# Row maxima of causal attention: split in bf16 parts by VectorE and turned once, instead of three rounds through TensorE and ScalarE

## The diff under test

The copy of `MX` to three fp32 images by ScalarE, the three rounds of fp32 transposes with the subtraction of the earlier parts (`LESS`) by TensorE, and the three ScalarE copies of each group are replaced. VectorE now splits a group's maxima itself, after the last `maxima` of the group: a cast to bf16, a subtraction, a cast, a subtraction, each waiting for the one before. All four read and write SBUF only; each handles 128x16 elements. TensorE then turns the three bf16 parts with two matmuls, and ScalarE copies them to `MR` once. `LESS` and its three small GpSimd operations in the setup go.

```diff
@@ -149,9 +149,8 @@
         KSUM = PRT[:, 1536:2048].rearrange("p (h d) -> p h d", d=16)
         PX = PRT[:, 0:2 * 3 * S].rearrange("p (a n) -> p a n", a=2)
         MX = sb("MX", [P, 2, 2, 2 * GP])
-        MXR = sb("MXR", [P, 2, 3, 2 * GP])
+        MXR = sb("MXR", [P, 2, 3, 2 * GP], BF16)
         MR = sb("MR", [P, 2, 2 * P], BF16)
-        LESS = sb("LESS", [P, 6 * GP], BF16)
         mx = sb("mx", [P, 4, 2])
         rden = sb("rden", [P, 2, 4])
 
@@ -497,9 +496,6 @@
             own(pool.memset(QSR[0][0:64, 1].bitcast(F32), 0.0))
             pool.memset(QSR[1][0:64, 1].bitcast(F32), 0.0).then_inc(ev("zero"), 1)
             const(pool.memset(MR[:], 0.0))
-            own(pool.memset(LESS[:], 0.0))
-            own(pool.tensor_scalar(LESS[:, 8:], identb[:, PART:PART + 16], -1.0, 1.0, ALU.mult, ALU.mult))
-            const(pool.tensor_tensor(LESS[:, 16:], LESS[:, 16:], identb[:, PART:PART + 8], ALU.subtract))
 
 
             pool.memset(dtw[0:3 * 2 * NS, :], 0.0).then_inc(ev("sel"), 1)
@@ -713,13 +709,9 @@
                                          ACT.Exp, scale=A2[:, k, i:i + 1])
                 ins.then_inc(ev("da"), 1)
 
-            def max_parts(g, j):
-
-                if j == 0:
-                    act.wait_ge(ev("mx"), GP * (g + 1))
-                    act.activation(MXR[:], MX[:, g % 2].unsqueeze(2).broadcast_to([P, 2, 3, 2 * GP]), ACT.Copy
-                                   ).then_inc(ev("mr"), 1)
-                act.wait_ge(ev("t_mm"), 3 * g + j + 1)
+            def max_parts(g):
+
+                act.wait_ge(ev("t_mm"), g + 1)
                 act.activation(MR[PART:PART + 6 * GP, g % 2, :], bank[O_BANK][PART:PART + 6 * GP, 0:S], ACT.Copy).then_inc(ev("mr"), 1)
 
             def exponentials(s, kt):
@@ -779,21 +771,17 @@
                     g = (s + 1) // GP
                     turnover = s % GP == GP - 1 and 0 < g < NGRP
                     if s == 0:
-                        max_parts(0, 0)
+                        max_parts(0)
                     if turnover:
-                        max_parts(g, 0)
+                        max_parts(g)
                     elif 2 <= s < 28 and s % 2 == 0:
                         heads_out(s // 2 - 1)
                     if first_of_slot and m + 1 < 2 * NS:
                         decay(m + 1)
                     first_of_slot = False
                     if s == 0:
-                        max_parts(0, 1)
-                        max_parts(0, 2)
                         act.wait_ge(ev("parts0"), 16 * 6)
                         act.wait_ge(ev("k_parts"), 16 * 6)
-                    if turnover:
-                        max_parts(g, 1)
                     if s >= 0:
                         for kt in range(2):
                             exponentials(s, kt)
@@ -801,8 +789,6 @@
                         heads_out(s // 2 - 1)
                     if s == 29:
                         att_rounds(EARLY[3:])
-                    if turnover:
-                        max_parts(g, 2)
                 if m == 29:
                     act.wait_ge(ev("scales"), 3)
                     att_rounds(EARLY[:3])
@@ -1139,15 +1125,24 @@
             def maxima(n):
 
                 u, g = n % GP, n // GP
-                if u == 0 and g >= 2:
-                    dve.wait_ge(ev("mr"), 4 * (g - 2) + 1)
                 dve.wait_ge(ev("s_mm"), 2 * n + 1)
                 full, part = SCORE_BANKS[n in (1, 3)]
                 dve.tensor_reduce(MX[:, g % 2, 1, 2 * u:2 * u + 2], bank[full][:].rearrange("p (j k) -> p j k", j=2),
                                   AX.X, ALU.max, negate=True)
                 dve.wait_ge(ev("s_mm"), 2 * n + 2)
-                dve.tensor_reduce(MX[:, g % 2, 0, 2 * u:2 * u + 2], bank[part][:, 0:2 * P].rearrange("p (j k) -> p j k", j=2),
-                                  AX.X, ALU.max, negate=True).then_inc(ev("mx"), 1)
+                ins = dve.tensor_reduce(MX[:, g % 2, 0, 2 * u:2 * u + 2],
+                                        bank[part][:, 0:2 * P].rearrange("p (j k) -> p j k", j=2), AX.X, ALU.max, negate=True)
+                if u < GP - 1:
+                    ins.then_inc(ev("mx"), 1)
+                    return
+
+                own(ins)
+                if g:
+                    dve.wait_ge(ev("t_mm"), g)
+                own(dve.tensor_copy(MXR[:, :, 0, :], MX[:, g % 2]))
+                own(dve.tensor_tensor(MX[:, g % 2], MX[:, g % 2], MXR[:, :, 0, :], ALU.subtract))
+                own(dve.tensor_copy(MXR[:, :, 1, :], MX[:, g % 2]))
+                dve.tensor_tensor(MXR[:, :, 2, :], MX[:, g % 2], MXR[:, :, 1, :], ALU.subtract).then_inc(ev("mx"), 1)
 
             def scan(m):
                 dve.wait_ge(ev("dbu"), m + 1)
@@ -1530,21 +1525,19 @@
                 mm(part[:, 0:2 * P].rearrange("p (j k) -> p j k", j=2), identb[:],
                    causal[:].unsqueeze(1).broadcast_to([P, 2, P]), False, True).then_inc(ev("s_mm"), 1)
 
-            def max_rows(g, j):
-
-                pe.wait_ge(ev("mr"), 4 * g + j + 1)
+            def max_rows(g):
+
+                pe.wait_ge(ev("mx"), GP * (g + 1))
                 for qt in range(2):
-                    ins = mm(bank[O_BANK][PART:PART + 6 * GP, qt * P:(qt + 1) * P], MXR[:, qt].rearrange("p r n -> p (r n)"), identf[:],
-                             qt == 0, qt == 1 and j == 0)
-                if j:
-                    ins = mm(bank[O_BANK][PART:PART + 6 * GP, 0:S], LESS[:], MR[:, g % 2, :], False, True)
+                    ins = mm(bank[O_BANK][PART:PART + 6 * GP, qt * P:(qt + 1) * P],
+                             MXR[:, qt].rearrange("p r n -> p (r n)"), identb[:], qt == 0, qt == 1)
                 ins.then_inc(ev("t_mm"), 1)
 
             def scores_t(s):
 
                 g, t, w, u, r = s // GP, s % GP, s // GP % 2, s % 2, s // 2 % 4
                 if t == 0:
-                    pe.wait_ge(ev("mr"), 4 * g + 4)
+                    pe.wait_ge(ev("mr"), g + 1)
                 if s:
                     pe.wait_ge(ev("exp0"), 2 * s - 1)
                 mm(bank[KT0_BANK][:].rearrange("p (j q) -> p j q", j=2), KSR[r][:, u, 0:P], QSR[r][:, :, u, :], True, False)
@@ -1570,7 +1563,7 @@
                 if u == 0 and g:
                     pe.wait_ge(ev("on0"), g)
                 if s % GP == GP - 1 and s + 1 < NPAIR:
-                    pe.wait_ge(ev("mr"), 4 * (s // GP + 1) + 4)
+                    pe.wait_ge(ev("mr"), s // GP + 2)
                 for j in range(2):
                     h = 2 * (n // 2 + PAIRS // 2 * u) + j
                     row = 32 * (2 * u + j)
@@ -1592,7 +1585,7 @@
                 pe.wait_ge(ev("cm"), CREDIT + m)
                 mm(bank[C_BANK][:], SEL[:, NS + m // 2, :], BC[:, m % 2 * 512:m % 2 * 512 + 512]).then_inc(ev("c_mm"), 1)
 
-            pe.wait_ge(consts, 6)
+            pe.wait_ge(consts, 5)
             pe.wait_ge(ev("bc"), 2)
             pe.wait_ge(ev("qk_raw"), 8)
             keep_clock(20, 1)
@@ -1603,7 +1596,7 @@
                 if m <= 29:
                     c_rows(m)
                 if m == 2:
-                    max_rows(0, 0)
+                    max_rows(0)
                 for n in MAXIMA_AT[m] if m < 3 else ():
                     scores(n)
                 if m < 2:
@@ -1619,21 +1612,14 @@
                     if s > 0:
                         values(s - 1)
                     if turnover:
-                        max_rows(g, 0)
-                    if s == 0:
-                        for j in (1, 2):
-                            max_rows(0, j)
+                        max_rows(g)
                     if m > 2 and s <= 27:
                         for n in MAXIMA_AT[m]:
                             scores(n)
-                    if turnover:
-                        max_rows(g, 1)
                     if s >= 2 and s % 2 == 0:
                         heads_turned(s // 2 - 1)
                     if 0 <= s <= 27:
                         scores_t(s)
-                    if turnover:
-                        max_rows(g, 2)
 
             values(NPAIR - 1)
             heads_turned(NPAIR // 2 - 1)
```

## The program it belongs to

```python
# first layer: attention on all 4 batches, 16 heads of 16, S = 256
attn = jnp.einsum('bhsd,bhtd->bhst', q, k) / np.sqrt(D).astype(np.float32)
attn = jnp.where(causal[None, None], attn, NEG_INF)
attn = jax.nn.softmax(attn, axis=-1)          # subtracts the maximum of each row
out = jnp.einsum('bhst,bhtd->bhsd', attn, v)
...
# the state-space layer, 256 channels x 16 states, over L = 256 steps
state = state * dA + (d * u)[..., None] * b[:, None, :]
y = jnp.einsum('bdn,bn->bd', state, c)
```

## Baseline

| | before |
|---|---|
| median of 2 runs | 433.32 us |
| the profiled execution | 432.95 us, span 431.2 us |
| busy in the span: PE, DVE, ACT, POOL | 85%, 71%, 55%, 52% |
| GpSimd `Y<-Y,PROD`, x32 | mean 2356 ns |
| GpSimd `scan_mem<-DTU,QTC` (`DBU`), x32 | mean 2375 ns |
| VectorE scan, x32 | mean 2281 ns |
| VectorE `PROD` (`read_out`), x32 | mean 1221 ns |
| VectorE two maxima of a pair | mean 685 and 415 ns |
| VectorE operations of 128x8 fp32 in SBUF (an inverse root, L999 to L1005) | mean 166 to 168 ns |
| ScalarE `MR<-bank`, x24 | mean 370 ns |

### One profiled run, no edit

How to read it: one execution, slowest core, us unless ns; L and a number is a source line. 1 busy time by engine, 2 the same in 40 slices (tenths; PEclk the granted TensorE clock), 3 DMA queues, 4 the chain that set the end, 5 groups by cost and what they waited for, 6 DMA issues and landing times.

```text
span 431.2 us, 5680 instructions; the slowest of 8 cores (408.2 to 431.2 us)
## 1 busy us (share of the span) xinstructions
PE 368.3 (85%) x1956; PEld 246.9 (57%) x1970; DVE 304.3 (71%) x555; ACT 239.1 (55%) x445; POOL 225.7 (52%) x187
## 2 busy tenths in 40 slices
PE   6999837778887797876878698989899989999997
PEld 2443323455555465554444446866697888875675
DVE  1678998899999999999897789888521136424221
ACT  2756956456666666656575759864352436522121
POOL 8270788979999999999842764670000000000000
PEclk9988866788888888899699888888786777888899
DMA  8903284654345643434000140007862400000000
GB/s 214 295 1 105 91 239 106 199 146 100 110 112 137 212 113 100 119 107 142 25 1 2 50 144 1 2 12 260 305 228 73 171 27 2 0 0 0 2 0 14
DMA packets 16414, 42.75 MB, mean 99 GB/s; under 512 B 2521, under 2 KB 7650, under 8 KB 14978
## 3 DMA queue, kind: packets, MB, share of 16 engines
q1 hardware_dynamic: 16386, 42.39, 32.5%
HBM read 37.99 MB, written 4.39 MB: 98 GB/s over the span
## 4 chain that ended last, share of the span: by engine, by line
PE 35%; DVE 12%; ACT 3%; POOL 2%; issue 1%; ACTq 0%; DVEq 0%
PE bank L1415 25%; PE decays L1415 5%; DVE stats L1010 1%; PE decays L1794 1%; POOL ny L572 1%; DVE XN L1029 1%; PE bank L1753 1%; DVE rm L1269 1%; DVE DA L1228 1%; PE bank L1884 1%; DVE X L1213 1%; ACT XN L771 1%; PE bank L1731 1%; PE decays L1955 1%; DVE XN L1243 1%
## 5 line engine op out<-in xcount | busy, mean ns | idle before, releaser
L552 POOL TENSOR_TENSOR Y<-Y,PROD 128x1024 f32<-128x1024 f32 x32 | 75.4, 2356 | 10.5 <-DVE PROD L1165 8.9
L542 POOL TENSOR_TENSOR scan_mem<-DTU,QTC 128x1024 f32<-128x1024 f32 x32 | 76.0, 2375 | 0.6 <-DVE DTU L1135 0.6
L1157 DVE TENSOR_TENSOR_SCAN DA<-decays,scan_mem 128x1024 f32<-128x1024 f32 x32 | 73.0, 2281 | 1.5 <-issue 0.6
L572 POOL TENSOR_TENSOR ny<-nv,halves_down 128x4 f32<-128x4 f32 (+1 forms) x8 | 7.2, 903 | 108.2 <-DVE nv L1019 108.1
L711 ACT ACTIVATE decays<-UD,A 128x510 f32<-128x510 f32 x64 | 41.5, 681 | 24.4 <-DVE DA L1157 21.5
L1415 PE MATMUL bank<-PRT,ATTN 128*17 128x256 f32 (+1 forms) x256 | 29.8, 358 | 18.7 <-DVE XN L1177 12.1
L1165 DVE TENSOR_TENSOR PROD<-DA,bank 128x1024 f32<-128x1024 f32 x32 | 39.1, 1221 | 3.5 <-remote 0.8
L1415 PE MATMUL bank<-KST,QST 128*128 128x128 f32 (+1 forms) x128 | 30.1, 352 | 9.3 <-DMA KST<-k_parts 5.6
L1415 PEld LDWEIGHTS bank<-KST,QST 128*128 128x128 f32 x128 | 23.7, 231 | 17.2 <-issue 14.9
L1415 PE MATMUL bank<-QST,KST 128*128 128x512 f32 x64 | 29.9, 467 | 1.5 <-ACT PRT L731 1.0
L1415 PEld LDWEIGHTS bank<-PRT,ATTN 128*17 128x17 f32 x256 | 12.6, 100 | 29.7 <-ACT PRT L733 20.0
(11 more groups left out here) (351 smaller groups left out, 911.3 us busy)
## 6 DMA issues: line engine op xcount, KB each, us to landing
QTC<-rows_b SPq DMA_DIRECT2D x16, 512.0 KB, 4.6
QST<-q_parts SPq DMA_DIRECT2D x64, 64.0 KB, 1.9
KST<-k_parts SPq DMA_DIRECT2D x16, 256.0 KB, 3.1
WEA<-we_dram SPq DMA_DIRECT2D x4, 768.0 KB, 10.0
WQ<-wq_dram SPq DMA_DIRECT2D x1, 2048.0 KB, 9.8
UD<-wo_dram SPq DMA_DIRECT2D x1, 2048.0 KB, 11.4
X<-x_dram SPq DMA_DIRECT2D x1, 1024.0 KB, 7.6
QK<-w_dram SPq DMA_DIRECT2D x1, 1024.0 KB, 11.3
```

What stands on the lines that cost most here:

```text
L542: pool.tensor_tensor(DBU[:, half].rearrange("p (k n) -> p k n", k=KD), DTU[:, :, cs], BROW[:, i % 2, cs].unsqueeze(1).broadcast_to([P, KD, ...
L552: pool.tensor_tensor(ys, ys, PROD[:, m % 2].rearrange("p (k b) l -> p k (b l)", k=KD), ALU.add).then_inc(ev("y_acc"), 1)
L572: pool.tensor_tensor(ny[:, t0:t0 + tiles], nv[:, t0:t0 + tiles], halves_down[:, 0:tiles], ALU.pow).then_inc(ev("root"), 1)
L1157: dve.tensor_tensor_scan(ST.rearrange("p g l -> p (g l)"), decays[:], DBU[:, m % 2], 0.0, ALU.mult, ALU.add).then_inc(ev("scan"), 1)
```

## Measured

The kernel now needs 6.6% more time.

The changed kernel takes 461.92 us (median of 11 runs, 460.97 to 463.21), the kernel before on the same chip 433.14 us. The ratio is 1.066, 95% interval 1.063 to 1.069: 28.8 us slower. The forecast was 461 us. Ratios and differences of times use only runs in which neither die of the chip was held back at a lower clock, which leaves two runs for the kernel with the first cast only and one or two for each kernel of the last pair of experiments; the traces of these kernels are of other runs.

The account below looks back on a forecast made before the run. The prediction took VectorE and GpSimd, both full in the middle stage, as the bound. It summed 433.3 + 30 (seven groups) + 1 (last group), taken down a little for overlapping waits, to 461 us, range 445 to 470.

Parts of the forecast that it names:

- two waits a group: In each group's split: the first new operation waits for GpSimd's add to end, the next for its product; 4.0 us of waiting.
- both full: Middle stage: VectorE busy 19.57 and GpSimd 19.99 of 20 us, so work added to VectorE lies on the path.
- one pair of rows before the scan: Trace of VectorE products of 128x512: 0.69 us alone, 1.76 us where a running GpSimd operation had to end first.
- two waits remain: In each group's split: whether casts, subtractions or both wait for GpSimd, two waits; with only one, about 448 us.
- 4.3 us for a group: Next scan after a group's split starts some 4.3 us late: 4.0 of waiting, 0.3 to 0.5 more of work.
- 30 us for the seven splits: Middle stage: seven groups, each with its next scan some 4.3 us late, cost 30 us.
- slack that the prediction had put at nothing: After each split: GpSimd's next add is late as well as the next scan, so no slack repays the 4.3 us.
- 1 us on the last group: Attention's tail: a net +1 us, as the tail gains but the later read-outs hold TensorE too.
- the shorter turn: Last group: first transposed scores need 4.3 us, one turn and one copy, instead of 7.2 after the maxima; some 3 saved.
- for waits that overlap: In the sum 433.3 + 30 + 1: taken down a little for overlapping waits, to 461 us.
- the relief of TensorE: TensorE, busy 16.66 of 20 us in the middle stage, gets less to do; beside the path except at the attention's two ends.

Follow-up runs that it names:

- the last pair of experiments: On one chip: the changed kernel with both casts reading a PSUM copy, 442.64 us, and the changed kernel unaltered, 445.87 us; the kernel before took 416.52 us.

## Review

### Why the prediction was right

**The main cause.** The forecast was 461 us, from two waits a group of VectorE for GpSimd, and 461.92 was measured, against 433.14 before. The loss of 28.8 us is VectorE waiting, in the split of the row maxima, for GpSimd operations of 2.33 to 2.36 us to end, two of them in all but one of the eight groups. In the changed kernel's trace the first cast of a group takes 1754 ns and the first subtraction 2001 ns on average, the same operations a moment later 174 and 175 ns: 27 us in eight groups. On a second chip, with all the split's operations reading the maxima from PSUM, and one operation more, the loss was 5 us. With the first cast from SBUF alone it was 10.6 us, with the first cast and the first subtraction 25.5.

**What bounds the stage.** The prediction took VectorE and GpSimd as both full, so that what is added to VectorE isn't repaid. That held: in the window from 155 to 175 us they were busy 19.57 and 19.99 of 20 us before, 19.47 and 15.51 after. GpSimd's idle time ahead of its add rose from 10.5 to 41.3 us. TensorE and ScalarE were relieved (TensorE from 368.3 to 363.4 us of busy time over the kernel, ScalarE from 239.1 to 233.2); what that was worth is told below.

**The two waits.** The prediction drew them from one pair of rows before the scan: a VectorE product of 128x512 took 0.69 us, and the next one, of the same size, 1.76 us where a GpSimd product ran. It called the first one alone, and that is a misreading: a GpSimd product had started 0.04 us behind it, and took 1.77 us, where one of twice the size takes 2.36. So GpSimd had waited there for VectorE, and then VectorE for GpSimd. For the forecast only the second wait counted. It then counted GpSimd operations: two are left after a read-out, and each holds one small operation, as GpSimd starts its next one before VectorE comes with its next. The trace after has just this: in the fourth group the cast ends 0.04 us after GpSimd's add, the subtraction 0.03 us after GpSimd's product, the last two wait for nothing. The one group whose maxima ended later, as GpSimd's add was ending and with one GpSimd operation left, had one wait. The Trainium skill, page "SBUF — State Buffer", section "Who interferes with whom", says the same of the kinds: a VectorE instruction with two SBUF inputs contends with a GpSimd instruction that reads SBUF, a cast can, when it takes the two-port mode, and one with at most one SBUF input outside that mode doesn't. The traces agree: the cast took 1.70 us from SBUF and 0.17 from PSUM, the first subtraction 2.26 us with both inputs in SBUF and 0.18 with one in PSUM, and the reduction from PSUM 0.41 us within GpSimd's add.

**Either kind suffices.** The prediction said that two waits remain whether casts, subtractions or both wait. With both casts reading PSUM, the two subtractions waited 1.27 and 1.84 us, and the loss was 26.1 us, against 29.4 for the changed kernel on that chip (one and two runs). A group whose two casts wait alone was not run.

**The size of a group's loss.** The forecast had 4.3 us for a group and 30 us for the seven splits between the first group's maxima and the last's. Before, VectorE went on 0.08 us ahead of the recorded end of a group's maxima:

```profile
130.23 0.41 DVE L1149 TENSOR_REDUCE MX<-bank 128x2 f32<-128x256 f32 x1
...
130.56 0.20 DVE L1176 RECIPROCAL rden<-bank 128x8 f32<-128x8 f32 x1
```

In the changed kernel it goes on 4.37 us after it:

```profile
139.42 0.41 DVE L1133 TENSOR_REDUCE MX<-bank 128x2 f32<-128x256 f32 x1
...
144.20 0.20 DVE L1171 RECIPROCAL rden<-bank 128x8 f32<-128x8 f32 x1
```

That is 4.4 us, and in five of the seven distances from one group's last maxima to the next group's no slack repaid it: each went from 18.64 to 23.08 us. But the seven splits came to 27.45 us, not 30, as the first two distances grew by only 2.7 and 2.6 us. The second one has the split with one wait instead of two. In the first there was slack that the prediction had put at nothing: VectorE's waits for scores in it fell from 1.5 to 0.8 us, and one of 0.8 us ahead of a read-out went.

**The tail.** The prediction put 1 us on the last group, 4.3 us of delay less some 3 for the shorter turn. It was 2.4 us (18.69 to 21.05 from the last maxima to GpSimd's last add), so on the slowest core the shorter turn is worth 2 us, not 3. The new turn itself is quick: its copy to `MR` ends 2.5 us after the split, at 239.13. But TensorE then has other scores and the next C rows ahead of the last group's first transposed scores, which start at 241.34, 2.0 us later after the maxima than before. How much the turn is worth is not firm: on three other cores the tail before was 16.8 us, and it grew by 4.2. The term for the seven splits, 2.6 us too high, the one for the tail, 1.4 us too low, and the some 3 us that the prediction took off "for waits that overlap", for which it had no row, brought the sum within 1 us. The mechanism and its size were right, the last microseconds were luck.

**What it left out.** The prediction counted the relief of TensorE as nothing inside the stage. With the split made beside the old three rounds, its results unused, the kernel lost 38.6 us, not 29: TensorE, held up during the split, then delayed the next read-outs and scores (3.8 and 4.1 us of VectorE's waits in that trace, 0 and 1.9 before). So the shorter turn is worth about 10 us once the waits are there. The forecast came out without this, as it added the waits to the pace of the kernel before, and the shorter turn kept further waits away. Without the waits it is worth some 3 us, an estimate: with the split on PSUM the five operations, 0.21 us apart, make 8.4 us in eight groups, and the loss was 5. TensorE's lower granted clock in the stage (0.71 from 155 to 175 us, from 0.81) had no part in the loss: over the stretch from the first to the last maxima the eight cores of the changed kernel had 0.74 to 0.84, and all took 156.3 to 156.5 us; on a third chip the slowest core took 156.53.

### What to carry to other kernels

Beside a GpSimd that works without pause, a small VectorE operation that reads two tensors from SBUF or casts from SBUF to SBUF lasts to the end of the GpSimd operation that runs when it comes: 1.1 to 2.4 us here, for operations that take 0.17 by themselves. Count the waits, not the elements. Put its input, or one of the two, in PSUM (5 us lost here instead of some 29), or let it come when GpSimd is idle. Such a wait stands in the profile as busy time of VectorE. It shows as one operation with two durations (174 ns and 2 us here), so compare the smallest with the mean, and look for new idle time of GpSimd behind it.

### What the runs showed of the hardware

A VectorE operation that waits gets through at the border between two GpSimd operations, even where they follow each other without a gap: the cast ended 0.07 us after the next GpSimd operation had begun (141.50, 141.57), and the operation 0.03 us behind it had to wait the whole of that one out. It must have come early enough: the second group's cast started at 95.11, 0.04 us before the add ended at 95.15 and 0.01 us before the product began, and it waited the product out.

GpSimd's own long operations were not lengthened by the splits: 2355 and 2370 ns on average after, 2356 and 2375 before. But GpSimd waits too where VectorE was first with a longer operation: just before the scan its product of 128x512 took 1.77 us, started 0.04 us behind a VectorE product of 0.69 us, and its first product of 128x1024 took 2.73 us, where the mean is 2.38, started 0.16 us behind a VectorE product of 0.68 us.
